# A four-layer graph network: mixing all pieces of two weight bases on TensorE inside a counting loop

### What is the reference?

```python
def rgcn_gate_layer(x, row, col, edge_type, basis, att, gate_w, root, bias):
    w = jnp.einsum('rb,bio->rio', att, basis)        # basis: 30 x 512 x 512, two relations
    x_j = x[col]
    msgs = []
    for r in range(NUM_RELATIONS):
        gate = jax.nn.sigmoid(x_j @ gate_w[r, :, 0])
        msgs.append(gate[:, None] * x_j @ w[r])
    msg = jnp.where((edge_type == 0)[:, None], msgs[0], msgs[1])
    agg = jax.ops.segment_sum(msg, row, num_segments=x.shape[0])
    return agg + x @ root + bias

h = jax.nn.relu(rgcn_gate_layer(x, row, col, edge_type, basis1, att1, gate_w1, root1, bias1))
out = rgcn_gate_layer(h, row, col, edge_type, basis2, att2, gate_w2, root2, bias2)
# third layer, for each edge:
edge_feat = jnp.concatenate([x[src], x[dst], edge_attr], axis=-1)
```

### What does the change do?

All 64 pieces of both bases (32 each) are mixed on TensorE, one per step of the counting loop from step 24 on, through five 1 MB slots instead of four and ten staging slots instead of six. VectorE's sums of the second basis are gone. The root products move into the loop (steps 61 to 77); all Y0 products now follow it, two through the single bank and eight over three banks. The records take the place of the two count matrices in memory, and are loaded at the end of the first stage, after the second layer's gathered sums, instead of at the start of the third layer's stage. There, the sums' banks are zeroed from a tile that doesn't wait for the bias rows.

```diff
-        w2_dram = dram("w2_scratch", (8, P // 2, D))
+        w2_dram = dram("w2_scratch", (8, P, D))
+        counts_rec = sb("counts_rec", [P, 2 * NT * NP], F32)
+        rec = counts_rec[:, 0:SC * REC].rearrange("p (t w) -> p t w", t=SC)
-            RING1, RING2, COLS1, COLS2, STAGE, HOT = 4, 4, 32, 16, 6, 4
+            RING, COLS, STAGE, HOT = 5, 32, 10, 4
-            MIX1_AFTER = [6, 7, 8, 9, 11, 13] + [24 + 45 * j // 26 for j in range(26)]
-            T0_AFTER, G0_AFTER, Y0_FROM, MIX2_FROM, SUM2_FROM = 68, 73, 76, 69, 50
-            Y0_IN_LOOP = ET - Y0_FROM
+            MIX_AFTER = [6, 7, 8, 9, 10, 12, 13] + [24 + 59 * j // 57 for j in range(2 * COLS - 7)]
+            T0_AFTER, G0_AFTER = 52, 57
+            R0_AFTER = (61, 65, 69, 73, 77)
+            Y0 = [(r, c) for c in range(NT) for r in range(2)]
 # TensorE, behind count(t)
-                    for j in range(COLS1):
-                        if MIX1_AFTER[j] == t:
+                    for n in range(2 * COLS):
+                        if MIX_AFTER[n] == t:
...
-                            mix(0, j, solo(("mix1", j)), RING1)
+                            mix(n, solo(piece(n)))
-                    if t >= MIX2_FROM and (t - MIX2_FROM) % 3 == 0:
-                        mix2_next()
-                    if t == Y0_FROM:
-                        pe.wait_ge(sem("w_rel1_in"), 16)
-                    if t >= Y0_FROM:
-                        y0_next()
-                pe.wait_ge(sem("root_in"), 16)
-                for c in range(NT):
-                    mix2_next()
-                    product(c, root, solo(("R0", c))).then_inc(sem("side_mm"), 1)
-                    mix2_next()
-                    if c < 2 * NT - Y0_IN_LOOP:
-                        y0_next()
-                for j in mix2_left:
-                    mix(1, j, solo(("mix2", j)), 2)
-                alone = len(side)
+                    if t in R0_AFTER:
+                        c = R0_AFTER.index(t)
+                        pe.wait_ge(sem("root_in"), 16)
+                        product(c, root, solo(("R0", c))).then_inc(sem("side_mm"), 1)
+                alone = len(side) + 2
+                pe.wait_ge(sem("w_rel1_in"), 16)
+                for r, c in Y0[:2]:
+                    product(c, w_rel[0][:, r, :, :], solo(("Y0", r, c))).then_inc(sem("side_mm"), 1)
+                pe.wait_ge(sem("packed"), 3 * NT)
+                for r, c in Y0[2:]:
+                    product(c, w_rel[0][:, r, :, :], turn(("Y0", r, c), alone)).then_inc(sem("side_mm"), 1)
 # SyncE queue
+                def load(n):
+                    if n >= RING:
+                        sp.wait_ge(sem("side_mm"), side[piece(n - RING)] + 1)
+                    src = a["basis1_rows"][n] if n < COLS else a["basis2_rows"][n - COLS]
+                    sp.dma_start(ring[0:QROWS, n % RING, :], src).then_inc(sem(f"basis_in{n % RING}"), 16)
...
+                for n in range(RING, 2 * COLS):
+                    load(n)
...
+                    if n > RING and n % 2 == 0:
+                        store(n - RING - 1)
...
+                sp.wait_ge(sem("sorted0"), 16 * ET)
+                sp.wait_ge(sem("sorted1"), 16 * ET)
+                sp.wait_ge(sem("all_edges"), 1)
+                sp.wait_ge(sem("o1_mm"), NT)
+                sp.dma_start(rec, rec3_dram.rearrange("(p t) w -> p t w", p=P)).then_inc(sem("rec_in"), 16)
 # VectorE
-                    if t >= SUM2_FROM:
-                        sum2(t - SUM2_FROM)
                 for c in range(NT):
                     unpack(2, c)
-                for n in range(ET - SUM2_FROM, 2 * NB):
-                    sum2(n)
+                later_records(1)
 # third layer's stage
-                for j in range(REC_PARTS):
-                    cols = slice(rec_cut[j], rec_cut[j + 1])
-                    sp.dma_start(rec[:, cols, :], rec3_dram.rearrange("(p t) w -> p t w", p=P)[:, cols, :]).then_inc(sem(f"rec_in{j}"), 16)
...
-                pe.wait_ge(sem("b2_rows"), 48)
-                pe.wait_ge(sem("b2_ones"), 1)
-                for c in range(NT):
-
-                    nc.tensor.matmul(PS[:, c, :], none, b2_rows, start=True, stop=False, skip_group_check=True)
+                for c in range(NT):
+
+                    nc.tensor.matmul(PS[:, c, :], none[:, 0:P], none, start=True, stop=False, skip_group_check=True)
```

More of the change, by code:

```diff
@@ L39 @@
 ROUND = 12582912.0
-LOW = 2
 assert ET == 3 * SUB and SUB * P < PACK and (PACK + 1) * SUB * P < 2**24 and NB * 4 <= QROWS
@@ L163, in rows_pe @@
                 m.then_inc(sem(tag + "_mm"), 1)
+        counts_rec = sb("counts_rec", [P, 2 * NT * NP], F32)
+        rec = counts_rec[:, 0:SC * REC].rearrange("p (t w) -> p t w", t=SC)
         early = ctx.enter_context(ExitStack())
         with early:
-            RING1, RING2, COLS1, COLS2, STAGE, HOT = 4, 4, 32, 16, 6, 4
+            RING, COLS, STAGE, HOT = 5, 32, 10, 4
             part_of = lambda p: slice(SUB * p, SUB * (p + 1))
             pairs_of = lambda h, cols: len(range(h, cols // 2, STAGE // 2))
-            counts = [sb(f"counts{r}", [P, NT, NP], F32, early) for r in range(2)]
+            counts = [counts_rec[:, NT * NP * r:NT * NP * (r + 1)].rearrange("p (c n) -> p c n", c=NT) for r in range(2)]
             w_rel = [sb(f"w_rel{l}", [P, 2, KT, D], F32, early) for l in range(2)]
-            ring1 = sb("ring1", [P, RING1, 4 * D], F32, early)
-            ring2 = sb("ring2", [P, RING2, LOW * D], F32, early)
+            ring = sb("ring", [P, RING, 4 * D], F32, early)
             y_more = sb("y_more", [P, 2, D], F32, early)
@@ L214, in gnn_stack @@
             group_id = part(10)
-            blank = ring2[:].rearrange("p b o -> p (b o)")[:, 0:SC // 2 * REC]
-            adj = ring1[:, 0:2, :].rearrange("p b o -> p (b o)")[:, 0:NT * NP].rearrange("p (c n) -> p c n", c=NT)
-            w_gcnT, w_dense = (ring2[:, 2 * j:2 * j + 2, :].rearrange("p b (k o) -> p (b k) o", o=D) for j in range(2))
+            blank = packed[:].rearrange("p c n -> p (c n)")[:, 0:SC // 2 * REC]
+            adj = ring[:, 0:2, :].rearrange("p b o -> p (b o)")[:, 0:NT * NP].rearrange("p (c n) -> p c n", c=NT)
+            w_gcnT, w_dense = (ring[:, 4, :].rearrange("p (k o) -> p k o", o=D), stage[:, 2:2 + KT, :])
             all_edges = packed
@@ L224, in y @@
                 n = NT * r + c
-                return ring1[:, 2 + n // 4, n % 4 * D:(n % 4 + 1) * D] if n < 8 else y_more[:, n - 8, :]
+                return ring[:, 2 + n // 4, n % 4 * D:(n % 4 + 1) * D] if n < 8 else y_more[:, n - 8, :]
             bias1, bias2, bdense_row, b1_row = (rows_in[:, j, :] for j in range(4))
@@ L231, in gnn_stack @@
             TAIL_OF = lambda c: (5, c * TAIL) if c < 4 else (6, 0)
-            MIX1_AFTER = [6, 7, 8, 9, 11, 13] + [24 + 45 * j // 26 for j in range(26)]
-            T0_AFTER, G0_AFTER, Y0_FROM, MIX2_FROM, SUM2_FROM = 68, 73, 76, 69, 50
-            Y0_IN_LOOP = ET - Y0_FROM
+            MIX_AFTER = [6, 7, 8, 9, 10, 12, 13] + [24 + 59 * j // 57 for j in range(2 * COLS - 7)]
+            T0_AFTER, G0_AFTER = 52, 57
+            R0_AFTER = (61, 65, 69, 73, 77)
+            Y0 = [(r, c) for c in range(NT) for r in range(2)]
+            piece = lambda n: ("mix1", n) if n < COLS else ("mix2", n - COLS)
+            assert MIX_AFTER[-1] < ET
             side = {}
@@ L286, in rank, with mix @@
                                      start=False, stop=True, skip_group_check=True).then_inc(sem("ranked"), 1)
-                def mix(l, j, bank, ring):
-                    pe.wait_ge(sem(f"basis{l + 1}_in{j % ring}"), 16 * (j // ring) + 16)
+                def mix(n, bank):
+                    pe.wait_ge(sem(f"basis_in{n % RING}"), 16 * (n // RING) + 16)
                     for c in range(4):
-                        m = nc.tensor.matmul(PS[32 * c:32 * c + 32, bank, :], mixer[l][:], ring1[0:QROWS, j % ring, c * D:(c + 1) * D],
+                        m = nc.tensor.matmul(PS[32 * c:32 * c + 32, bank, :], mixer[n // COLS][:], ring[0:QROWS, n % RING, c * D:(c + 1) * D],
                                              start=True, stop=True)
@@ L347, in _ @@
                         rank(0)
-                    for j in range(COLS1):
-                        if MIX1_AFTER[j] == t:
-                            if j == 0:
+                    for n in range(2 * COLS):
+                        if MIX_AFTER[n] == t:
+                            if n == 0:
                                 pe.wait_ge(sem("mixer"), 4)
-                            if j == 6:
+                            if n == 7:
                                 pe.wait_ge(sem("rank_read"), 2)
-                            mix(0, j, solo(("mix1", j)), RING1)
+                            mix(n, solo(piece(n)))
                     if 0 <= t - T0_AFTER < NT:
@@ L361, in _ @@
                         gates(0, range(NT), solo("G0"))
-                    if t >= MIX2_FROM and (t - MIX2_FROM) % 3 == 0:
-                        mix2_next()
```

(138 more changed lines are left out.)

38 lines of the change are left out of this document (4 added, 34 removed).

### Where does the old version spend its time?

One profiled execution on the slowest core, in us unless ns is written; L12 is line 12 of the kernel. 1 busy time (PEld: TensorE's weight loads), 2 busy tenths in 40 slices (PEclk: granted clock), 3 DMA queues, 4 the chain that ended last, 5 costly groups with the idle time before them and its releaser, 6 DMA issues. The chain is left out here.

```text
span 1468.3 us, 15019 instructions
## 1 busy us (share of the span) xinstructions
PE 1279.4 (87%) x4889; PEld 650.0 (44%) x4913; DVE 773.0 (53%) x1522; ACT 501.2 (34%) x860; POOL 461.7 (31%) x469
## 2 busy tenths in 40 slices
PE   7659789789798997699999999999999774869994
PEld 3324354234343443455555555555555441435552
DVE  4537971851023241267777777777776246225553
ACT  1011212201100210356666666666666220114442
POOL 1532772471570000423333333333330000036551
PEclk9879989999899999699999999999999887889998
DMA  9469782682100002823233322222330100035552
GB/s 352 150 219 339 300 329 99 213 307 92 49 26 1 0 9 96 310 75 88 91 88 91 88 87 86 86 87 86 88 89 10 58 0 0 0 125 168 162 169 74
DMA packets 54194, 175.84 MB, mean 120 GB/s; under 512 B 12421, under 2 KB 12965, under 8 KB 47464
## 3 DMA queue, kind: packets, MB, share of 16 engines
q0 software_dynamic: 30960, 90.43, 20.0%
q1 hardware_dynamic: 23160, 84.45, 15.6%
HBM read 160.32 MB, written 14.52 MB: 119 GB/s over the span
## 5 line engine op out<-in xcount | busy, mean ns | idle before, releaser
L1188 PE MATMUL PS<-w,hidT 128*128 128x512 f32 x696 | 324.4, 609 | 0.0
L1046 POOL DMA_INDIRECT got_i<-table_i,rec x87 | 83.7, 962 | 464.6 <-DVE pair_sum L1073 316.5
L549 POOL DMA_INDIRECT rec_scratch<-rec_src,slot_row x168 | 187.9, 1118 | 131.9 <-issue 50.3
L1188 PEld LDWEIGHTS PS<-w,hidT 128*128 128x128 f32 x696 | 126.0, 191 | 137.1 <-issue 126.8
L1138 ACT ACTIVATE grow<-grow,two 128x512 f32<-128x512 f32 x174 | 125.6, 722 | 168.6 <-DVE grow L1082 168.6
L1080 DVE TENSOR_SCALAR grow<-grow 128x512 f32<-128x512 f32 x174 | 74.4, 428 | 157.5 <-ACT grow L1133 157.5
L261 PE MATMUL PS<-is_src,is_dst 128*128 128x512 bf16 x396 | 107.2, 400 | 23.2 <-DVE is_src L596 18.1
L1082 DVE SCALAR_TENSOR_TENSOR grow<-grow 128x512 f32<-128x512 f32 x174 | 120.5, 693 | 6.0
L309 PE MATMUL PS<-w_rel,hT 128*128 128x512 f32 x240 | 109.2, 606 | 12.8 <-issue 10.7
L1133 ACT ACTIVATE grow<-PS 128x512 f32<-128x512 f32 x174 | 102.2, 587 | 45.5 <-PE PS L1188 37.4
L1143 ACT ACTIVATE grow<-grow 128x512 f32<-128x512 f32 x174 | 108.6, 624 | 2.8
(11 more groups left out here) (205 smaller groups left out, 1650.0 us busy)
## 6 DMA issues: line engine op xcount, KB each, us to landing
ring<-basis_rows SPq DMA_DIRECT2D x48, 1024.0 KB
ring<-basis_low POOLq DMA_DIRECT2D x30, 512.0 KB
w_scratch<-stage SPq DMA_DIRECT2D x96, 32.0 KB
rec_scratch<-ring POOLq DMA_DIRECT2D x2, 1496.0 KB, 14.9
rec<-rec_scratch SPq DMA_DIRECT2D x4, 748.0 KB
rec_src<-edge_rec SPq DMA_DIRECT2D x3, 952.0 KB, 11.6
rec_scratch<-rec_src,slot_row POOLq DMA_INDIRECT x168
root<-L_gnn_root SPq DMA_DIRECT2D x2, 1024.0 KB
```

What stands on the lines that cost most here:

```text
L549: nc.gpsimd.indirect_dma_start(out=(rec5_dram, rec3_dram)[d], out_offset=bass.IndirectOffsetOnAxis(ap=slot_row[:, d, t:t + 1], axis=0), in ...
L1046: nc.gpsimd.indirect_dma_start(out=got[s][:, t % GOT3, :], out_offset=None, in_=tables[0][s], in_offset=bass.IndirectOffsetOnAxis(ap=idx[: ...
L1188: m = nc.tensor.matmul(o, hidT[:, t % 2, k * P:(k + 1) * P], w2[:, k, :], start=False, stop=(k == KT - 1), skip_group_check=True)
```

### What were the times without the change?

| | us |
|---|---|
| median of 3 runs (1465.76 to 1472.45) | 1467.93 |
| profiled execution, its own time | 1470.13 |
| its span in the trace | 1468.3 |
| TensorE matmul busy | 1279.4 (87%) |
| VectorE busy | 773.0 (53%) |
| ScalarE busy | 501.2 (34%) |
| GpSimd busy | 461.7 (31%) |

### What was predicted before the run?

Limits in turn: idling around the sort, loads near 341 GB/s, then a serial TensorE tail. Earlier gathering (8 us) plus early records (7 us) give 15 us, so 1453 us; range 1436 to 1474.

### What happened to the run time?

Change in run time: +8.1%.

| | before | after |
|---|---|---|
| median us | 1472.12 (1465.76 to 1475.52) | 1590.83 (1583.1 to 1595.34) |
| ratio, 95% interval | | 1.0812 (1.0786 to 1.0838) |
| span of the profiled execution | 1468.3 | 1589.2 |
| last count of the loop ends (us from the start) | 253.2 | 389.8 |
| first gathered sum | 312.3 | 451.1 |

The account below looks back on a forecast made before the run.

Parts of the forecast that it names:

- The loop resumes at about 80 us: Counting loop: twelve pieces can be in or under way before piece 7 is mixed, at roughly 80 us.
- Loads pace the loop, 186 us from there to its end: Counting loop: loads at 341 GB/s set the pace; 52 pieces take 160 us, other traffic 26 us; ends near 266 us.
- Ten Y0 products in 37 us, then the gathered sums: Behind the loop: ten products at 3.5 to 4.4 us take 37 us; gathering starts near 304 us instead of 312.
- Records loaded early give 7 us: Third layer's start: the 3 MB of records come in an earlier DMA-idle stretch, gaining 7 us of 12.5.
- The strongest other way: Loop: only about 300 GB/s, TensorE's clock falling; loop ends near 290 us, time 1476 us; chance of slower 0.16.
- the main sum: Whole kernel: 8 us at gathering's start plus 7 us from records, 15 us in sum, 1453 us; chance of faster 0.66.

### Why was the prediction wrong: a wait that kept GpSimd's scatters apart was removed?

The prediction was 15 us faster, 1453 us; the change cost 119 us, 1590.8 instead of 1472.1. **The main cause is the unbroken run of 112 GpSimd scatters that it made.** Before, 0.5 MB loads on the same queue, from the fifth on each waiting for VectorE's sums, stood between them: GpSimd waited from 90 to 136 us, and then issued a load between every three scatters. With the sums the loads went, and their waits. GpSimd issued a scatter every 1.26 us from 52 to 194 us, and from about 65 us on TensorE's matmuls took effect late, from 94 us on 2.80 us apart (22.4 us for the 8 records of a mix, 28.0 us for the 10 of a count). With the 84 short scatters tied to the loop's steps and nothing else changed the kernel took 1483.5 us instead of 1590.8 (1.006 of the kernel before instead of 1.081); with that run alone put into the kernel before, it took 1573.3 instead of 1476.5.

Point by point:

- **The loop resumes at about 80 us.** This is the step that failed. The half-idle window from 50 to 100 us was read as the sort's own waiting, which would stay as it was, and the pace of GpSimd's scatters was put at nothing. But in that window GpSimd was busy for 31 us, and the DMA engines are idle there because loads wait for mixes, mixes for ScalarE, and ScalarE for TensorE. The window was the start of the same effect, from the first 28 scatters; it ended in the kernel before because GpSimd was then made to wait. In the changed kernel the loop resumed at 195 us; with the 84 short scatters tied to the steps, at some 92 to 97 us, so the estimate was 12 us early or more even without the run.
- **Loads pace the loop, 186 us from there to its end.** The length came out, the reason didn't. With the scatters tied to the steps the loop ran from about 97 to 281 us, 184 us, but TensorE was busy for 164.5 of 185 us, and only 4.5 us of its waiting was for loads. Loads were dense between 100 and 150 us (390 GB/s, DMA share 1.00); from 200 to 275 us TensorE was busy for 70.0 of 75 us, with a count and a mix about every 2.5 us and, in between, the five root products of 3.7 us that were moved into the loop and that the prediction gave no TensorE time. The agreement is luck. In the changed kernel the loop took 195 us from its late start.
- **Ten Y0 products in 37 us, then the gathered sums.** Too small: 61.3 us from the last count to the first gathered sum in the changed kernel, of which 8.8 are a wait for the first weights, whose load stands behind the last store on the SyncE queue, and 13.3 fall beside the next 28 scatters. With the 84 short scatters tied to the steps and the 56 later ones spaced it was 49.5 us (331.5 less 282.0), and the 8.9 us for the weights stayed.
- **Records loaded early give 7 us.** Some 5 us came: the idle time ahead of the third layer's first transposes fell from 10.0 to 5.2 us, and the stretch from these to the layer's first products from 27.3 to 26.9.
- **The strongest other way: loads, stores and scatters together reach only 300 GB/s, gathering starts 15 us later than before, 1476 us.** Not what cost the 119 us, and not the limit either: loads reached 390 GB/s. But with the scatters spaced the numbers lie nearer to this case than to the main sum: 308 GB/s over the loop, with TensorE busy, and a first gathered sum 19.2 us later than before.

With every run of scatters behind step 25 broken up, the changed kernel took 1459.7 us, 0.9924 of the kernel before, which is close to the forecast in sum but not in its terms. The first gathered sum came 19.2 us later than in the kernel before (331.5 instead of 312.3), not 8 earlier. The stretch from there to the third layer's first transpose was 26.1 us shorter (248.8 instead of 274.9): 5.1 us of it at the records, and 10.0 us because the kernel before waits that long in the second layer's products, beside 28 scatters that start at 358 us; the other 11 us aren't taken apart here. So this change, with GpSimd's scatters spaced, gained mainly where the prediction had looked for nothing.

Several things about the cause are shown: it needs no part of the change but the run; it follows the run to other places (with the 84 scatters held behind the loop, TensorE waited 50.3 us ahead of the first gathered sum); a busy GpSimd isn't enough (with a memset behind each scatter, one every 2.10 us, GpSimd was busy for 46 of 50 us and the kernel took 1490.8 us); and an eighth of the rows in each scatter leaves the time at 1591.6 us. Nor is it enough that two or three scatters stand close: tied to the steps they came in such groups, 1.26 us apart and one in 1.72 us on average, and TensorE was busy for 45 of 50 us. Four of the six experiments are single executions; what is read from them is tens of us of waiting in the trace or some 100 us of time, and the kernel before spread over 21 us. What isn't shown is the path by which GpSimd's instructions hold TensorE's back, nor how long or how dense a run must be.

The distances of the releases could be read as matmuls because they come in program order. The Trainium skill's page "TensorE: Matmul & The Clock Gate", in "The mechanism" of its part on packing small matmuls, says that matmuls start and end strictly in order; the trace agrees, with mix and count released in turn, 22.4 and 28.0 us apart. That a scatter costs about the same with 16 rows (0.84 us) as with 128 (0.96 us) goes with a fixed part. The Trainium skill's page "DMA: Bandwidth & Descriptors", in "Latency and other measured facts", puts the first byte of a DMA issued by GpSimd at about 1 us, for the work of emitting it; no run here shows when a scatter's first byte moves.

### What carries over to other kernels?

When a change removes work from an engine, ask what waited for that work, and what the waiting kept apart: here the loads that went had set the pace of a queue that nobody was looking at. Read a window in which all engines idle by the one that doesn't, and follow the waits until they end at a producer whose records say that it was long done. In this kernel the long series of indirect DMAs belonged spread over the stretch in which it may run, tied to a counter of the loop beside it. And check a sum term by term when its total comes out: here the loop's length agreed while another engine set it.

### What did the runs show of the hardware that was not expected?

- Beside an unbroken run of GpSimd's indirect DMAs, one every 1.14 to 1.26 us, TensorE's matmuls took effect 2.80 us apart, 512 and 128 columns alike, while ScalarE's release of TensorE took 0.05 us. With one every 2.10 us, or in twos and threes with pauses, nothing of it was left.
- It came late and went late. In the changed kernel the first late release had been due 10.9 us after the run began (a mix recorded as ended at 62.9 us let ScalarE go at 73.4, the run began at 52.0); with the run behind the loop it came only some 38 us in. With 16 rows in each scatter it lasted until 193.8 us, and the last scatter had ended at 183.3.
- The share of the DMA engines didn't show it: 0.02 in the worst stretches, at 1 GB/s (125 to 150 us of the changed kernel).
- The records of the matmuls hid it: a mix stood there with 1.94 us, and only those who waited for it showed the 43 us.
